# Logit block: five first-layer planes through TensorE, second-layer moments from accumulators, softmax in the gather stage

## What was changed

In the logit block one of the three plane sums and three of the six products stay on VectorE; ScalarE takes the rest by accumulating squares. The network runs in five chunks of 1536 columns. For five of the six first-layer planes TensorE multiplies the three feature planes with scaled identity matrices into PSUM, and ScalarE moves the result to a ring of four in SBUF with scale and shift; the sixth is made as before. The second layer's moments come from accumulators: sums from VectorE's last pass, squares about a shift from ScalarE. The third layer takes one of its three terms through TensorE. The last normalisation, bend and softmax move into the gather stage, batch by batch, on ScalarE and VectorE; what GpSimd did in that stage moves to VectorE, so GpSimd has no work there.

```diff
-                for i in range(3):
+                for i in range(2):
                     nc.scalar.activation(planes[:, i, :], planes[:, i, :], ACT.Identity,
                                          accum_out=small["sum3"][:, i:i + 1]).then_inc(astep, 1)
-                act.wait_ge(astep, CH * A_PER + 3)
+                act.wait_ge(astep, CH * A_PER + 2)
...
+                dve.wait_ge(vstep, CH * V_PER + 1)
+                v.tensor_reduce(small["sum3"][:, 2:3], planes[:, 2, :], AX.X, ALU.add).then_inc(vstep, 1)
+                dve.wait_ge(vstep, CH * V_PER + 2)
...
+                def make(n):
+                    c, j = divmod(n, MADE)
+                    if n >= 2:
+                        pe.wait_ge(h1_ready, n - 1)
+                    for s in range(SUB):
+                        for i in range(3):
+                            m = nc.tensor.matmul(made_ps[n % 2][:, s, :], diag[:, j, i, :], planes[:, i, bass.ts(c * SUB + s, BN)],
+                                                 start=(i == 0), stop=(i == 2))
+                    m.then_inc(made, 1)
+                total(0, S["sum3"][:], 3)
+                pe.wait_ge(diag_ready, 1)
+                make(0)
+                make(1)
+                pe.wait_ge(squared, 3)
+                pe.wait_ge(crossed, 3)
+                total(1, S["cov"][:], 6)
+                for n in range(2, NC * MADE):
+                    make(n)
...
+                pe.wait_ge(diag_ready, 2)
+                for c in range(NC):
+                    pe.wait_ge(g_ready, c * G_PER + 2)
+                    if c >= 2:
+                        pe.wait_ge(h3_step, (c - 2) * H3_PER + 3)
+                    for s in range(SUB):
+                        nc.tensor.matmul(made_ps[c % 2][:, s, :], bend3[:, 0, :], planes[:, 2, bass.ts(c * SUB + s, BN)], start=True, stop=False)
+                        m = nc.tensor.matmul(made_ps[c % 2][:, s, :], bend3[:, 1, :], h1[:, c % 2, bass.ts(s, BN)], start=False, stop=True)
+                    m.then_inc(bent, 1)
...
+                def move(n):
+                    j = n % MADE + 1
+                    act.wait_ge(made, n + 1)
+                    if n >= TRING:
+                        cc, jj = divmod(n - TRING, MADE)
+                        act.wait_ge(term, cc * T_PER + 6 + (jj + 1) * (C2 + 1))
+                    a.activation(h1[:, n % TRING, :], made_ps[n % 2][:].rearrange("p s w -> p (s w)"), ACT.Identity,
+                                 scale=S["a1"][:, j:j + 1], bias=S["bb"][:, j:j + 1]).then_inc(h1_ready, 1)
+                act.wait_ge(mean_ready, 1)
+                for n, i in enumerate((0, 1, 2)):
+                    if n:
+                        act.wait_ge(squared, n)
+                    a.activation(sq[:], planes[:, i, :], ACT.Square, bias=S["nmean"][:, i:i + 1],
+                                 accum_out=S["cov"][:, n:n + 1]).then_inc(squared, 1)
...
+                act.wait_ge(bn_ready, 1)
+                def first(c):
+                    if c > 0:
+                        act.wait_ge(term, (c - 1) * T_PER + 6)
+                    a.activation(own[:], planes[:, 0, cols(c)], ACT.Identity, scale=own_row[:, 0:1], bias=S["bb"][:, 0:1]).then_inc(own_first, 1)
+                def moments(c):
+                    act.wait_ge(term, (c + 1) * T_PER)
+                    act.wait_ge(shift_ready, 1)
                     for i in range(C2):
...
+                        if c + i > 0:
+                            act.wait_ge(moment, c * C2 + i)
+                        a.activation(sq2[:], planes[:, i, cols(c)], ACT.Square, bias=shift[:, i:i + 1],
+                                     accum_out=hsq[:, i, c:c + 1]).then_inc(moment, 1)
+                first(0)
+                for c in range(NC):
+                    for j in range(MADE):
+                        move(c * MADE + j)
+                        if j == 1 and c > 0:
+                            moments(c - 1)
+                        if j == 2 and c + 1 < NC:
+                            first(c + 1)
+                moments(NC - 1)
...
+                act.wait_ge(bn_ready, 2)
+                def affine(c, i):
+                    a.activation(planes[:, i, cols(c)], planes[:, i, cols(c)], ACT.Identity,
+                                 scale=S["a2"][:, i:i + 1], bias=S["bb2"][:, i:i + 1]).then_inc(g_ready, 1)
+                for c in range(NC):
+                    affine(c, 2)
+                    act.wait_ge(g_ready, c * G_PER + 1)
+                    if c >= 2:
+                        act.wait_ge(bent, c - 1)
+                    a.activation(h1[:, c % 2, :], planes[:, 2, cols(c)], ACT.Relu).then_inc(g_ready, 1)
+                    affine(c, 0)
+                    affine(c, 1)
...
+                for j in range(MADE):
+                    for i in range(3):
+                        m = v.tensor_scalar(diag[:, j, i, :], con["ident"], S["mat"][:, j + 1, i:i + 1], None, ALU.mult)
+                m.then_inc(diag_ready, 1)
+                for n, factor in enumerate((SLOPE, 1.0 - SLOPE)):
+                    m = v.tensor_scalar(bend3[:, n, :], con["ident"], w3b[:, 2:3], factor, ALU.mult, ALU.mult)
+                m.then_inc(diag_ready, 1)
                 dve.wait_ge(summed, 1)
...
+                pairs = [(0, 0), (1, 1), (2, 2), (0, 1), (0, 2), (1, 2)]
+                for n, (i, k) in enumerate(pairs[3:]):
+                    if n:
+                        dve.wait_ge(crossed, n)
+                    v.scalar_tensor_tensor(junk[:], planes[:, i, :], S["mean"][:, i:i + 1], planes[:, k, :],
+                                           ALU.subtract, ALU.mult, accum_out=S["cov"][:, 3 + n:4 + n]).then_inc(crossed, 1)
...
+                def mixed(c):
+                    at = c * T_PER
+                    dve.wait_ge(own_first, c + 1)
+                    for i in (1, 2):
+                        if i == 2:
+                            dve.wait_ge(term, at + 1)
+                        v.scalar_tensor_tensor(own[:], planes[:, i, cols(c)], own_row[:, i:i + 1], own[:], ALU.mult, ALU.add).then_inc(term, 1)
+                    dve.wait_ge(term, at + 2)
+                    v.scalar_tensor_tensor(own[:], own[:], SLOPE, own[:], ALU.mult, ALU.max).then_inc(term, 1)
+                    dve.wait_ge(term, at + 3)
+                    for i in range(C2):
+                        v.tensor_scalar(h2[:, i, :], own[:], w2b[:, i, 0:1], None, ALU.mult).then_inc(term, 1)
+                for c in range(NC):
+                    mixed(c)
+                    for j in range(MADE):
+                        n = c * MADE + j
+                        at = c * T_PER + 6 + j * (C2 + 1)
+                        src = h1[:, n % TRING, :]
+                        dve.wait_ge(h1_ready, n + 1)
+                        v.scalar_tensor_tensor(src, src, SLOPE, src, ALU.mult, ALU.max).then_inc(term, 1)
+                        dve.wait_ge(term, at + 1)
                         for i in range(C2):
...
+                            wij, acc = w2b[:, i, j + 1:j + 2], h2[:, i, :]
+                            if j < MADE - 1:
+                                m = v.scalar_tensor_tensor(acc, src, wij, acc, ALU.mult, ALU.add)
                             else:
...
+                                m = v.scalar_tensor_tensor(planes[:, i, cols(c)], src, wij, acc, ALU.mult, ALU.add,
+                                                           accum_out=hsum[:, i, c:c + 1])
+                            m.then_inc(term, 1)
+                    if c == 0:
+                        dve.wait_ge(term, T_PER)
+                        v.tensor_scalar(shift[:], hsum[:, :, 0], -1.0 / CW, None, ALU.mult).then_inc(shift_ready, 1)
...
+                dve.wait_ge(term, NC * T_PER)
...
-                dve.wait_ge(g_out, C2 + 1)
-                do(v.scalar_tensor_tensor(planes[:, 0, :], planes[:, 0, :], SLOPE, planes[:, 0, :], ALU.mult, ALU.max))
-                m = B * QUADS
-                att = planes[:, 0, :].rearrange("p (m k t) -> p m t k", m=m, t=QT)
-                flat = planes[:, 0, :].rearrange("p (m k t) -> p m k t", m=m, t=QT)
-                do(v.tensor_reduce(mxp[:], att, AX.X, ALU.max))
-                v.tensor_tensor(flat, flat, mxp[:].rearrange("p m (o t) -> p m o t", o=1).to_broadcast([P, m, K, QT]),
-                                ALU.subtract).then_inc(e_in, 1)
-                dve.wait_ge(e_out, 1)
-                do(v.tensor_reduce(smp[:], att, AX.X, ALU.add))
-                do(v.reciprocal(smp[:], smp[:]))
-                do(v.tensor_tensor(flat, flat, smp[:].rearrange("p m (o t) -> p m o t", o=1).to_broadcast([P, m, K, QT]), ALU.mult))
...
+                for c in range(NC):
+                    g0, g1 = planes[:, 0, cols(c)], planes[:, 1, cols(c)]
+                    dve.wait_ge(g_ready, c * G_PER + 3)
+                    v.scalar_tensor_tensor(g0, g0, SLOPE, g0, ALU.mult, ALU.max).then_inc(h3_step, 1)
+                    dve.wait_ge(g_ready, c * G_PER + 4)
```

(165 more changed lines are left out.)

199 lines of the change are left out of this document (70 added, 129 removed).

## What the kernel has to compute

```python
def _bn(h, g, b):
    mu = jnp.mean(h, axis=(0, 1, 2), keepdims=True)
    var = jnp.var(h, axis=(0, 1, 2), keepdims=True)
    return (h - mu) * jax.lax.rsqrt(var + EPS_BN) * g + b
...
    sph = jnp.stack([rho, theta, phi], axis=-1)
    feat = jnp.concatenate([sph, sph - jnp.mean(sph, axis=-1, keepdims=True)], axis=-1)
    lrelu = lambda h: jax.nn.leaky_relu(h, 0.2)
    h = lrelu(_bn(feat @ W1.T, g1, b1))
    h = lrelu(_bn(h @ W2.T, g2, b2))
    h = lrelu(_bn(h @ W3.T, g3, b3))
    att = jax.nn.softmax(h[..., 0], axis=-1)
    xk = x.transpose(0, 2, 1)[bidx, idx]
    agg = jnp.einsum('bnkc,bnk->bnc', xk, att)
    return x + agg.transpose(0, 2, 1)
```

## Baseline

| | before |
|---|---|
| median of three runs | 6926.59 us (6912.48 to 6935.65) |
| profiled execution, its own time | 6927.13 us |
| its span | 6925.3 us, mean granted TensorE clock 0.79 |
| busy over the span | PE 72%, PEld 42%, DVE 80%, ACT 57%, POOL 35% |
| logit block without its head (features), 5116 to 5662 us | DVE 482.9 us of 546 |
| gather stage, 5800 to 6900 us of it | PE 1037.15 us, DVE 916.60 us, ACT 779.78 us busy of 1100 |

### One profiled run, no edit

How to read it: one execution, slowest core, us unless ns; L and a number is a source line. 1 busy time by engine, 2 the same in 40 slices (tenths; PEclk the granted TensorE clock), 3 DMA queues, 4 the chain that set the end, 5 groups by cost and what they waited for, 6 DMA issues and landing times. The chain is left out here.

```text
span 6925.3 us, 166962 instructions
## 1 busy us (share of the span) xinstructions
PE 4994.0 (72%) x63824; PEld 2889.3 (42%) x63824; DVE 5517.1 (80%) x7158; ACT 3973.8 (57%) x8974; POOL 2391.2 (35%) x3108
## 2 busy tenths in 40 slices
PE   6887887878778787878878778884000029999999
PEld 3444444444444444444444444442000017676676
DVE  8877777878778777877877878873779988888887
ACT  4666655666566566665655556665322237777776
POOL 2444444444444444544544444443000001111111
PEclk8878878887887887887887787885555559999999
DMA  1000000000000000000000000000000000000000
GB/s 37 13 14 14 14 14 26 14 14 14 14 14 26 14 14 14 14 14 26 14 14 14 14 14 26 14 7 4 0 0 0 0 7 33 29 30 29 32 29 27
DMA packets 35795, 114.00 MB, mean 16 GB/s; under 512 B 5488, under 2 KB 6128, under 8 KB 34800
## 3 DMA queue, kind: packets, MB, share of 16 engines
q1 hardware_dynamic: 34928, 102.28, 4.2%
HBM read 68.71 MB, written 33.55 MB: 15 GB/s over the span
## 5 line engine op out<-in xcount | busy, mean ns | idle before, releaser
L550 ACT ACTIVATE ohT<-oh_ps,cst 128x512 bf16<-128x512 f32 x1920 | 1277.1, 691 | 388.1 <-PE oh_ps L430 383.3
L448 PE MATMUL g_ps<-tparts,ohT 128*128 128x24 bf16 x23040 | 921.5, 178 | 797.6 <-ACT ohT L550 787.7
L448 PEld LDWEIGHTS g_ps<-tparts,ohT 128*128 128x128 bf16 x23040 | 765.3, 100 | 1438.2 <-ACT ohT L550 1336.0
L794 DVE MAX8 vals<-pd_sb 128x8 f32<-128x1024 f32 x1024 | 1205.3, 1213 | 133.2 <-ACT pd_sb L550 112.5
L799 DVE FIND_INDEX8 idx<-vals,pd_sb 128x8 uint16<-128x1024 f32 x1024 | 1244.2, 1218 | 0.0
L801 DVE MATCH_REPLACE8 pd_sb<-vals,pd_sb 128x1024 f32<-128x1024 f32 x768 | 927.7, 1208 | 0.0
L430 PE MATMUL oh_ps<-bitsT,code 128*128 128x512 bf16 x1920 | 872.7, 460 | 2.2 <-ACT bitsT L707 2.2
L550 ACT ACTIVATE pd_sb<-pd_ps,nxx 128x512 f32<-128x512 f32 x512 | 355.1, 694 | 864.9 <-PE pd_ps L354 864.2
L1684 PEld LDWEIGHTS e_a_ps<-planes,e_oh 120*128 120x128 bf16 x24576 | 688.1, 97 | 244.1 <-issue 179.1
L818 DVE TENSOR_REDUCE mx<-s_ps 128x8 f32<-128x512 f32 x256 | 176.5, 689 | 721.1 <-PE s_ps L389 721.1
L1500 ACT COPY e_at<-e_a_ps 128x512 f32<-128x512 f32 x512 | 546.0, 1066 | 328.5 <-PE e_a_ps L1684 324.2
(11 more groups left out here) (200 smaller groups left out, 7531.6 us busy)
## 6 DMA issues: line engine op xcount, KB each, us to landing
ctx_s<-in_ctx SPq DMA_DIRECT2D x32, 512.0 KB, 4.2
maskb<-in_mask_Bx1x_ff SPq DMA_DIRECT2D x32, 512.0 KB, 5.0
x_s<-in_x SPq DMA_DIRECT2D x32, 512.0 KB, 5.8
y_spill<-y_s SPq DMA_DIRECT2D x32, 512.0 KB, 2.9
e_y<-y_spill SPq DMA_DIRECT2D x32, 512.0 KB, 4.1
out<-e_o SPq DMA_DIRECT2D x64, 256.0 KB, 2.0
pd_sb<-in_shape_constants SPq DMA_DIRECT2D x1, 1024.0 KB, 5.0
cst<-in_shape_constants SPq DMA_DIRECT2D x1, 242.5 KB, 2.6
```

The lines of the kernel that those rows point to most:

```text
L448: m = nc.tensor.matmul(g_ps[:, k % GK, t, :], ohT[:, k % 2, bass.ts(t, P)], tparts[:, par, part, :], start=(part == 0), stop=(part == PART ...
L550: return nc.scalar.activation(dst, src, func, scale=scale, bias=bias)
L794: nc.vector.max(vals[:, i, :], pd_sb[:, (t + i) % RING, :]).then_inc(topk_step, 1)
```

## Expected

VectorE alone was taken to bind the kernel between pair and gather stage. The terms summed as 6927 - 29 - 87 - 29 - 64 + 26 = 6744; the prediction was 6748 us, range 6705 to 6805.

## Measured

The edit saved 2.5% of the run time.

| | before | changed |
|---|---|---|
| median (first timing) | 6931.12 us (4 runs) | 6748.63 us (4 runs, 6742.75 to 6766.14) |
| ratio, 95% interval | | 0.9746 (0.972 to 0.9772) |
| span of the profiled execution | 6925.3 us | 6740.7 us |

The changed kernel is 2.5% faster, 182 us by the medians. A second timing beside the last experiment gave 6764.13 against 6914.98 us, ratio 0.9778 (0.976 to 0.9796).

What follows compares the result with a forecast made beforehand.

Steps and rivals of the forecast that it cites:

- The mechanism: Between pair and gather stage: VectorE alone binds, busy 483 of 546 us, so what leaves it leaves the span.
- The forecast of 87 less: First and second layer, 305 us: five chunks of 42 us make 211, with the start 218, so 87 less.
- TensorE stays just under VectorE only at full clock: First and second layer: TensorE's planes take 38 us a chunk at full clock, just under VectorE's 42.
- The rival: Clock stays at half in the layer, 25 planes take 385 us, gather loses 2.5 a batch: 6965 us; slower 0.02.
- The price of a record: TensorE's planes in the first layer: 0.43 us per record at full clock, two records per f32 product, 7.7 a plane.
- Sums and products: Logit block's sums and covariances, 77 us: work shared with ScalarE, expected 48, so 29 less.
- statistics and third layer: Second-layer statistics and third layer, 97 us: statistics passes go, the rest chunked over three engines: 68, so 29 less.
- The softmax move: Softmax stretch, 67 us, leaves the logit block entirely; about 3 return at the gather stage's head: 64 less.
- The head of the gather stage: Start of the gather stage: the softmax's first batch returns about 3 us there.
- The term that was mis-sized: Gather stage, given the softmax work 32 times: costs 0.8 us a batch, 26 in all.
- The place: Gather stage: multiply and digit cut stand ahead of the second one-hot, where TensorE has no lead; 0.8 us a batch.

Runs made afterwards that it cites:

- the last experiment: Changed kernel with the softmax's last multiply and the digit cut moved behind the second one-hot of a half batch: 6737.83 us against 6764.13 for the unedited changed kernel.

## Looking back

### Why the prediction was right

The mechanism was right: VectorE bound the logit block, and taking passes from it made the kernel faster. That the time was met to 1 us (6748.6 for 6748 forecast) is luck. The forecast's terms add up to 6744, the 4 us up to 6748 have no reason, and of the terms one was too small by about 8 us while a stage that the change does not touch happened to be 13.7 us shorter. So the terms are judged one by one.

**The main cause of the measured outcome**: VectorE bound the logit block (289 of 305 us busy in its longest stretch), and five of six first-layer planes no longer need two of its six passes each. That stretch fell from 305.1 to 218.3 us. With those planes made on VectorE again and all else as changed, it took 311.0 us and the kernel 6840.6: 92.7 us hang on this alone, and VectorE waited for none of the 25 made planes.

**The size of that term** came out by two misses that cancel. The forecast of 87 less was made of five chunks of 42 us, with passes of about 1.7 us, and 7 us for the start. The passes took 1.75 to 1.82 us, as a pass over 1536 columns costs more than its share of one over 3840 (1.69), so a chunk took 43.3 us, 5.4 more in five. The start took 1.9 us, 5.1 less.

**TensorE stays just under VectorE only at full clock**: this was the condition on which the sum stood, with 385 us for the planes if the clock stayed at half. The granted clock was 0.50 in this stretch before, where TensorE had nothing to do; fed with planes it was 1.00 from 5160 to 5200 us and 0.92 over the whole stretch, with 182 of 218 us busy. The rival did not occur. The price of a record was read from a row where four took 1.96 us, which is 0.49 apiece, and yet put at 0.43; at 0.49 a chunk's 90 records would take 44 us, more than the 42 of VectorE. Measured are 182.48 us for 414 records, 0.44 apiece and 39.7 a chunk, below VectorE's 43.3, so the order of the two was forecast rightly, from a row that did not show it.

**Sums and products, statistics and third layer**: 29 less was forecast for each; 29.3 and 31.1 were measured. Neither was changed back alone; in the first VectorE is busy 41.2 us where it was 54.3, in the second 48.8 where it was 85.8. The kernel with the changed network but the old softmax and the old gather stage was 142 us faster than before on the clock and 147 by the stretches.

**The softmax move**: 67.4 us left the logit block, as read. The head of the gather stage gave back 3.5 (forecast 3): TensorE's second turn of pair rows starts 34.0 us into the stage and no longer 30.6.

**The term that was mis-sized is the gather stage's**: 0.8 us a batch, 26 in all, was forecast beside the head's 3. Measured in four executions with the changed gather stage are 1299.5 to 1307.3 us, with that of before 1262.5 and 1272.1; the means differ by 37, which leaves 33 to 34 beside the head, a little over 1 us a batch. The place was rightly named: the multiply and the digit cut ahead of the second one-hot raise TensorE's wait from between 0.49 and 0.58 us to 1.12, and with the two moved one group later 15.6 us of the gather stage came back. That is less than the 26 given to it. What the forecast left out is the end of each loop of two batches: the half batch with the loop's end takes 22.30 us and no longer 21.55 to 21.58, 13 times, which is 9 to 10 us. The last 8 or so are spread over the other half batches and were not separated.

Part of both is the lower clock. Behind the 1.12 us wait four float32 records took 3.3 to 3.4 us in place of 1.96 in 5 of 13 turns; where the same wait was 0.49 to 0.58 us the clock did not fall. At the loop's end shown here TensorE was idle for 3.43 us and then worked at a granted clock of 0.50. The Trainium skill, page "TensorE: Matmul & The Clock Gate", section "HAM oscillation — how this bites in real kernels", describes a like chain: its kernel waits for a DMA at each turn of a loop, and the next turn starts cold. The order of events in this trace agrees.

```profile
6009.00:6013.00 4.00, 0.57 (x3) 0.22 (x3) 2.40 (x5) 1.33 (x2) 0.00 (x0) 0.75 0.27 95
6013.00:6017.00 4.00, 3.57 (x102) 3.46 (x102) 3.15 (x7) 2.63 (x3) 0.00 (x0) 0.50 0.30 110
6017.00:6021.00 4.00, 4.00 (x35) 1.74 (x35) 4.00 (x8) 0.22 (x1) 0.00 (x0) 0.50 0.02 4
6021.00:6025.00 4.00, 4.00 (x95) 2.86 (x92) 4.00 (x10) 2.27 (x3) 0.00 (x0) 0.97 0.02 4
```

These are windows of the changed kernel around one loop's end: the length, then the busy time of TensorE's products, its weight loads, VectorE, ScalarE and GpSimd, then the granted clock. After the gap TensorE works for some 8 us at half clock.

**What hid the miss**: the pair stage, which the change does not touch, was 13.7 us shorter in the changed kernel's profile. A second timing of the same kernel gave 6764 us, with that stage 10 us longer than before. By the stretches alone the change is worth 147 + 67 - 37 = 177 us, beside the 182 and 151 that the two timings gave.

**What the gap at the loop's end goes with**: no semaphore ends it, but the trace also lists DMA packets of the kind "instruction", 16 KB each. At every one of the 13 loop ends in all eight profiles such a packet starts between 0.5 us before and 0.3 us after TensorE runs dry, and TensorE starts again 1.6 to 2.3 us after the packet has landed. In the kernel before, the packet takes 1.09 us in the mean and the gap is 2.49; in the changed kernel 1.79 and 3.16. So the gap looks like a wait for instructions, and its growth is that of the packet's time. No run tested it, and why the packet takes longer is open. VectorE's code in the gather stage grew, and in about half of the changed kernel's loop ends another instruction packet is still in flight.

**Left open**: the kernel whose planes are made without TensorE has the changed gather stage too, but a packet of 1.06 us and a gap of 2.45 at the loop's end. It does not get off more cheaply: a few microseconds later TensorE stops a second time, for 1.4 to 3.1 us and again with no semaphore to wait for, so that its following half batch is slower (21.44 us for 20.58). One such turn:

```profile
5783.23 0.48 PE L1819 MATMUL e_pr_ps<-e_identb,e_rowsb 128*120 128x128 bf16 x5 [2.48 <-issue]
5783.61 1.04 PE L1840 MATMUL e_a_ps<-planes,e_oh 120*128 120x32 bf16 x35
5787.22 1.79 PE L1840 MATMUL e_a_ps<-planes,e_oh 120*128 120x32 bf16 x61 [2.57 <-issue]
```

What decides between one long gap and two is not shown.

### What to carry to other kernels

Where one engine is busy for a whole stretch, count its passes, give an idle engine the part that removes passes, and check that the helper keeps pace at the clock it will then be granted. Work moved into a stage that is bound elsewhere isn't free because the engine idles on average: it costs where it stands ahead of the operand that the binding engine waits for next, and more when TensorE then falls to its lower clock. The end of a loop can be part of the price too. When a forecast meets the time, compare stretch by stretch all the same.

### What the runs showed of the hardware that was not expected

- A short wait can be followed by the lower clock: behind 1.12 us of waiting, four float32 records took 3.3 to 3.4 us instead of 1.96 in 5 of 13 turns, in each of two executions of the changed kernel; behind 0.44 to 0.58 us they took 1.96.
- At the end of a loop of two batches TensorE stood idle for 2.2 to 3.7 us with no semaphore to wait for, and started again 1.6 to 2.3 us after a 16 KB instruction packet had landed. In the changed kernel it then worked at the lower clock, for some 8 us in the turn shown.
- VectorE's one-hots are slower beside GpSimd: in the changed kernel with the rows on GpSimd they took 1262 ns in the mean (up to 1666 beside a GpSimd instruction), without GpSimd 1220. The kernel's time was the same with the rows on either engine (6749.8 and 6748.6 us).
- The same kernel's pair stage of 5.1 ms ended 23.7 us apart in two executions, mostly in steps of about 3 us a batch.
